# State-space mixer: two products kept in their PSUM banks, one state product moved, one weight split spread over two steps

## The edit

- The sum of `p_intra` and `x_skip` is written back into `p_intra`, where it was written to `y` in SBUF. The product with the gate reads it there and writes `y`. The next step's products into `p_intra` now wait for that product (`y_done`) where they waited for the sum (`y_sum`).
- The carried term is written back into `p_inter`, and added to `x_skip` from there. The next matmul into `p_inter` waits for that sum (`skip_sum`) where it waited for the carried term.
- The wait for the squares of two steps before (`sq_done`) moves from the carried term and the sum to the product with the gate, the one writer of `y` that is left.
- The state's product with its decay stands right behind the carried term's sum, where it stood behind taps and accumulation.
- The high and low parts of the B and C weights are made one in step 9 and one in step 10 of a group, both behind that step's `y` on VectorE, where both were made in step 9 ahead of it. The load that overwrites the first raw tile waits for the first split alone.

```diff
--- before.py
+++ after.py
@@ -1214,7 +1214,7 @@
 
                             unit = g * 2 + half + 1
                             if c < 4 and half:
-                                sp.wait_ge(front.bc_w_split, g * 2 + 4)
+                                sp.wait_ge(front.bc_w_split, g * 2 + 3 + c - 2)
                             else:
                                 sp.wait_ge(front.x_w_split, unit * UT + max(c - 3, 0))
                             front.to_raw(sp, d["w_x"][:, 1 - half], g, half, c - 2)
@@ -1309,7 +1309,7 @@
                             flip_y(*before)
                             if carries(c):
                                 pe.wait_ge(state_done, n_feeds(g, k))
-                                wait(pe, carried_done, n_carries(g, k))
+                                wait(pe, skip_sum, n_carries(g, k))
                                 pe.matmul(p_inter[:], BC[:, 1, cols], state[:].rearrange("p h e -> p (h e)"),
                                           start=True, stop=True).then_inc(inter_done, 1)
                             for i, e in convs:
@@ -1330,7 +1330,7 @@
 
                         pe.wait_ge(decay_done, s + 1)
                         pe.wait_ge(xdt_done, s + 1)
-                        wait(pe, y_sum, s)
+                        wait(pe, y_done, s)
                         for h in range(UNIT_HEADS):
                             m = pe.matmul(p_intra[:, h * HEAD_P:(h + 1) * HEAD_P], decay[:, k % 2, h], xdt[:, h],
                                           start=True, stop=True)
@@ -1542,13 +1542,12 @@
                         dve.wait_ge(skip_sum, n_carries(g, k) + 1)
                     else:
                         dve.wait_ge(xskip_done, s + 1)
-                    yk = y[:, k % 2]
-                    wait(dve, sq_done, s - 1)
-                    dve.tensor_tensor(yk, p_intra[:], xskip[:].rearrange("p h e -> p (h e)"),
+                    dve.tensor_tensor(p_intra[:], p_intra[:], xskip[:].rearrange("p h e -> p (h e)"),
                                       ALU.add).then_inc(y_sum, 1)
                     dve.wait_ge(sg_done, s + 1)
+                    wait(dve, sq_done, s - 1)
                     dve.wait_ge(y_sum, s + 1)
-                    dve.tensor_tensor(yk, yk, sg[:], ALU.mult).then_inc(y_done, 1)
+                    dve.tensor_tensor(y[:, k % 2], p_intra[:], sg[:], ALU.mult).then_inc(y_done, 1)
 
                 def group(g, first, last):
 
@@ -1585,13 +1584,15 @@
                             nc_ = n_carries(g, k)
                             dve.wait_ge(inter_done, nc_ + 1)
 
-                            wait(dve, sq_done, s - 1)
-                            carried = y[:, k % 2].rearrange("p (h e) -> p h e", h=UNIT_HEADS)
-                            dve.tensor_tensor(carried, p_inter[:].rearrange("p (h e) -> p h e", h=UNIT_HEADS),
-                                              over(exps[:, 0, c, mine], HEAD_P), ALU.mult).then_inc(carried_done, 1)
+                            carried = p_inter[:].rearrange("p (h e) -> p h e", h=UNIT_HEADS)
+                            dve.tensor_tensor(carried, carried, over(exps[:, 0, c, mine], HEAD_P),
+                                              ALU.mult).then_inc(carried_done, 1)
                             dve.wait_ge(carried_done, nc_ + 1)
                             dve.wait_ge(xskip_done, s + 1)
-                            dve.tensor_tensor(xskip[:], xskip[:], carried, ALU.add).then_inc(skip_sum, 1)
+                            dve.tensor_tensor(xskip[:], carried, xskip[:], ALU.add).then_inc(skip_sum, 1)
+                            if feeds(c):
+                                dve.tensor_tensor(state[:], state[:], over(exps[:, 2, c, mine], HEAD_P),
+                                                  ALU.mult).then_inc(state_steps, 1)
                         if not (first and k == 0) and before[1] >= CHUNKS:
                             mean_square(*before)
                         if k == STEPS - 1 and not last:
@@ -1617,9 +1618,6 @@
                         if 3 <= c < 3 + UT and not (last and half):
 
                             front.x_high_part(dve, g * 5 + 4 + 3 * half + (c - 3) // 2, c - 3)
-                        if k == CHUNKS + 1 and not last:
-                            for j in range(2):
-                                front.bc_high_part(dve, g * 5 + 6, j)
                         if c == 0:
                             out_low_part(g * 2 + half, half)
                         if feeds(c):
@@ -1627,8 +1625,6 @@
                             flat = state[:].rearrange("p h e -> p (h e)")
                             dve.wait_ge(st_done, nf + 1)
                             if carries(c):
-                                dve.tensor_tensor(state[:], state[:], over(exps[:, 2, c, mine], HEAD_P),
-                                                  ALU.mult).then_inc(state_steps, 1)
                                 per = SEQS * (CPS - 2)
                                 before_ = sum(feeds(i % CHUNKS) and carries(i % CHUNKS) for i in range(k))
                                 dve.wait_ge(state_steps, g * (2 * per) + before_ + 1)
@@ -1638,6 +1634,8 @@
                         make_y(g, k)
                         if summed and c == 0:
                             out_sum(*before)
+                        if half and c in (1, 2) and not last:
+                            front.bc_high_part(dve, g * 5 + 6, c - 1)
 
                 groups(dve, group)
                 y_low_part(GROUPS - 1, STEPS - 1)
@@ -1703,9 +1701,8 @@
                             inverse_rms(*before)
                         if 3 <= c < 3 + UT and not (last and half):
                             front.x_low_part(pool, g * 2 + half + 1, c - 3)
-                        if k == CHUNKS + 1 and not last:
-                            for j in range(2):
-                                front.bc_low_part(pool, g + 1, j)
+                        if half and c in (1, 2) and not last:
+                            front.bc_low_part(pool, g + 1, c - 1)
                         if c == CHUNKS - 1 and not (last and half):
 
                             pool.wait_ge(gate_done, s + 1)
```

## The program it belongs to

```python
def _ssd(x, A, Bm, Cm, Dp, dt, dt_bias):
    ...
    scores = jnp.einsum('bcihn,bcjhn->bcijh', Cc, Bc) * Ldec * dtc[:, :, None, :, :]
    y_intra = jnp.einsum('bcijh,bcjhp->bcihp', scores, xc)
    dlast = jnp.exp(cum[:, :, -1:, :] - cum)
    states = jnp.einsum('bcjh,bcjhn,bcjhp->bchpn', dtc * dlast, Bc, xc)
    cdec = jnp.exp(cum[:, :, -1, :])

    def step(s, inp):
        st, dc = inp
        return (dc[:, :, None, None] * s + st, s)
    ...
    y_inter = jnp.einsum('bcihn,bchpn->bcihp', Cc * jnp.exp(cum)[..., None], prev)
    y = (y_intra + y_inter).reshape(b, l, H, P) + Dp[None, None, :, None] * x
    return y
...
g = y * jax.nn.silu(gate)
gg = g.reshape(b, l, G, GS)
var = jnp.mean(gg * gg, axis=-1, keepdims=True)
g = (gg * jax.lax.rsqrt(var + EPS)).reshape(b, l, INTER) * norm_w
return g @ out_w.T
```

## Baseline

| what | value |
|---|---|
| time, median of 3 (lowest to highest) | 2201.43 us (2200.91 to 2201.49) |
| the profiled execution's own time | 2196.24 us |
| its span in the trace | 2194.2 us |
| TensorE matmul busy (share of the span) | 2069.0 us (94%) |
| VectorE busy | 1680.6 us (77%) |
| ScalarE busy | 1441.9 us (66%) |
| GpSimd busy | 1165.0 us (53%) |
| in 1045 to 1250 us, in the mixer: TensorE, VectorE, ScalarE, GpSimd busy | 201.34, 163.82, 149.07, 119.49 of 205 us |
| granted TensorE clock, mean | 0.982 |

### One profiled run, no edit

The page is one execution under the profiler, slowest core; times in us unless marked ns, Lnnn a source line. Parts: engine busy times, 40 slices in busy tenths (PEclk is TensorE's granted clock), DMA queues, the critical chain, the costliest instruction groups (busy, mean ns, idle before and its releaser), DMA issues. The chain is left out here.

```text
span 2194.2 us, 32403 instructions
## 1 busy us (share of the span) xinstructions
PE 2069.0 (94%) x10968; PEld 1617.7 (74%) x10968; DVE 1680.6 (77%) x2864; ACT 1441.9 (66%) x2823; POOL 1165.0 (53%) x976
## 2 busy tenths in 40 slices
PE   8899896899999999999999999999999999999868
PEld 4566575687778788777887788778777777787655
DVE  4777584878887888788778877886788688868766
ACT  2566524777777777867776778677867776768631
POOL 3554240556556565565565656564656565646531
PEclk9999997999999999999999999999999999999979
DMA  4000011312131212221322122212121221121111
GB/s 163 1 0 0 1 54 40 93 68 87 39 100 58 91 45 91 78 82 38 102 73 73 63 77 73 73 64 80 70 79 56 85 90 62 49 87 58 39 37 39
DMA packets 72194, 140.28 MB, mean 64 GB/s; under 512 B 34449, under 2 KB 35473, under 8 KB 67826
## 3 DMA queue, kind: packets, MB, share of 16 engines
q1 hardware_dynamic: 72050, 138.44, 19.1%
HBM read 134.74 MB, written 3.67 MB: 63 GB/s over the span
## 5 line engine op out<-in xcount | busy, mean ns | idle before, releaser
L92 PE MATMUL p_mix<-x_high,w_x 128*128 128x512 f32 x1024 | 382.3, 435 | 8.9 <-DVE conv L764 7.5
L92 PE MATMUL p_out<-w_out,yT 128*128 128x512 f32 x1536 | 379.7, 396 | 8.0 <-DVE yT L1513 5.8
L1696 POOL TENSOR_TENSOR wq_t<-wq_t,cb 128x1024 f32<-128x1024 f32 x128 | 331.7, 2592 | 79.1 <-DVE cb L1570 73.2
L764 DVE SCALAR_TENSOR_TENSOR conv<-p_mix,unit_small,conv 128x511 f32<-128x511 f32 (+2 forms) x384 | 286.8, 747 | 75.8 <-ACT conv L744 66.8
L92 PEld LDWEIGHTS p_out<-w_out,yT 128*128 128x128 f32 x1536 | 288.7, 190 | 74.3 <-DVE yT L1513 10.1
L92 PE MATMUL p_gate<-w_gate,x_high 128*128 128x512 f32 x1024 | 327.5, 401 | 0.2 <-ACT silu_gate L1406 0.2
L1398 ACT ACTIVATE wq_t<-wq_t,minus_cum 128x128 f32<-128x128 f32 x1024 | 313.9, 389 | 1.4
L92 PEld LDWEIGHTS p_mix<-x_high,w_x 128*128 128x128 f32 x1024 | 194.1, 190 | 71.4 <-issue 22.2
L1335 PEld LDWEIGHTS p_intra<-x_dt,wq_t 128*128 128x128 f32 x2048 | 241.0, 192 | 4.5 <-POOL wq_t L1696 2.2
L1335 PE MATMUL p_intra<-x_dt,wq_t 128*128 128x64 f32 x2048 | 242.8, 272 | 1.0 <-POOL wq_t L1696 1.0
L783 POOL TENSOR_TENSOR w_x<-w_raw_tiles,w_x 128x512 fp32r<-128x512 f32 x64 | 87.5, 1367 | 252.9 <-DVE w_x L772 249.6
(11 more groups left out here) (228 smaller groups left out, 4203.6 us busy)
## 6 DMA issues: line engine op xcount, KB each, us to landing
cum_all<-cum_rows SPq DMA_DIRECT2D x128, 512.0 KB, 3.7
w_staged<-in_w_gate SPq DMA_DIRECT2D x16, 1024.0 KB, 6.0
w_raw_tiles<-in_w_x SPq DMA_DIRECT2D x64, 256.0 KB, 3.0
w_staged<-in_w_out SPq DMA_DIRECT2D x16, 1024.0 KB, 4.9
w_raw_tiles<-in_w_bc SPq DMA_DIRECT2D x16, 256.0 KB, 2.7
x<-in_x SPq DMA_DIRECT2D x1, 2048.0 KB, 17.3
out<-z SPq DMA_DIRECT2D x8, 256.0 KB, 2.0
wqkv<-in_wqkv SPq DMA_DIRECT2D x4, 384.0 KB, 5.5
```

Of the source, the lines that this page charges most:

```text
L92: last = pe.matmul(dst, left[a](k), right[b](k), start=k == 0 and n_ == 0, stop=stop and k == tiles - 1 and n_ == 2)
L764: m = dve.scalar_tensor_tensor(self.conv[:, par, back:], self.p_mix[:, bank, 0:SEQ - back], w[:, TAPS - 1 - back:TAPS - back], self.conv[: ...
L1696: pool.tensor_tensor(decay[:, k % 2], decay[:, k % 2], cb[:, c].unsqueeze(1).to_broadcast([P, UNIT_HEADS, P]), ALU.mult).then_inc(decay_do ...
```

## Forecast, written ahead of the run

TensorE was taken to bound the mixer, busy in 201.34 of 205 us. From 2201.4 us, 13 us and 3 us gained and 1 us lost gave 2186 us, in 8 cases of 10 between 2177 and 2199 us.

## Measured

Run time stayed within half a per cent, down by 0.34%.

| | before | after |
|---|---|---|
| median of 8 (lowest to highest) | 2201.46 us (2193.93 to 2205.61) | 2193.82 us (2189.73 to 2197.12) |
| ratio to before, 95% interval | | 0.9966 (0.9954 to 0.9977) |
| span of the profiled execution | 2194.2 us | 2191.5 us |
| TensorE, VectorE, GpSimd busy | 2069.0, 1680.6, 1165.0 us | 2073.1, 1551.3, 1094.1 us |

The kernel is faster by 0.34%, some 7.6 us. VectorE was relieved of 129 us to get there.

What follows compares the result with a forecast made beforehand.

Steps and rivals of the forecast that it cites:

- 13 us gained on waits for y: Product with the gate at each half group's end, about 1 us shorter 15 times, removes about 13 of TensorE's 15.0 us.
- 3 us on the taps' bank: The bank comes free earlier as the sum and product ahead of it are shorter: 3 of 7.9 us of TensorE's waits.
- 1 us lost by the moved state product: The decay, now ahead of the taps in some steps, may push them later by a few tenths; counted as 1 us.
- The prediction's own way to slower: The decay, 1.10 us in 63 steps, delays taps and copies; 0.2 us each reaching TensorE, PSUM writes eating the gain: 2214 us.
- 15 waits: TensorE's waits for y in the mixer, up to 1.5 us each, 15.0 us in all, placed at each half group's end.
- The durations: VectorE's operations given a PSUM operand were all expected near 0.69 us, from 1.10 and 1.00 us in the mean.
- 80 us were counted: VectorE time saved by shorter products and sums: about 0.41 us x 125 and 0.32 us x 94, nearly all off the path.
- The weight split: The split of the B and C weights leaves a burst and has time to spare; no term in the sum.
- The waits swapped from y_sum to y_done and from carried_done to skip_sum: New waits cost nothing: TensorE has already waited for y_done when it flips y, and skip_sum is a step old.

## Review

### Why the kernel got faster by half of what was predicted

The prediction was 2186 us, from a sum of 13 us gained on waits for y, 3 us on the taps' bank, and 1 us lost by the moved state product. The direction was right, the gain just under half of the forecast (7.6 us of 15.4 us by the medians).

**The main cause of the measured outcome.** Parts of the change work against each other. Keeping the sums in PSUM alone took 12.0 us off the first seven groups (13.1 us off the mixer) and gave a ratio of 0.9935. The moved state product, together with the new weight split, then took half of it back through one step in sixteen: in step 10 of a group it starts beside GpSimd's masking of the decay and takes 2.20 us. With the product put back in that step alone it takes 0.68 us, the first seven groups fall from 1481.0 to 1467.7 us, and the kernel reaches 0.9904 of before, against 0.9966 with the change as it is.

**The step that failed: the price of the moved product.** The prediction counted 1 us for "a few tenths" on the taps, in all. With all state products put back the first seven groups are 12.5 us shorter than in the changed kernel. The prediction's own way to slower had the right instruction but spread its cost over all 63 steps; it fell on one step in each of seven groups. Four things were missed:

- An average hid the sizes. The mean of 1.10 us is made of 39 products of 0.68 or 0.69 us, 23 of 1.76 to 1.79 us and one of 1.53 us; what the product becomes at a new place depends on what GpSimd does there. Of the three products and sums that the change touches, and that had both inputs in SBUF, only this one kept them there, and it was moved next to GpSimd's longest operation.
- In step 10 VectorE has no slack from the carried term to y, so what stands there reaches the flip. Of 1.5 us more, 0.96 us became a wait for y at step 11.
- It stands ahead of the taps, so ScalarE's activation of the taps comes late too, and behind it the exponentials, the gate, the copies of yT and of x_tokens. Against the kernel with it put back in step 10, step 11 took 1.1 us and step 12 0.8 us longer in each of seven groups: (2.56 + 5.16) / 7 and (6.44 - 1.03) / 7.
- The parts were priced one by one, and they are not independent. With the old weight split the moved product costs only 2.3 us over seven groups (1474.6 to 1476.9 us), because it also leaves the chain ahead of y in step 9 and saves 1.1 us at step 10 each time. With the new split that saving has already been made.

**The gain of the shorter products: near in its sum, wrong in place, and so in part luck.** The prediction had 13 us from waits for y and 3 us from the taps' bank; with the sums in PSUM alone seven groups got 12.0 us shorter. But of the 15.0 us of waits for y only 8.4 us went, and of the waits for the taps' bank 1.8 us. The prediction put the waits for y at the end of each half group, and took 1.68 us for the gate product there. It took that at the end of the first half and 1.00 us at the end of the second. It did shrink to 0.69 us, and the intervals there moved by 0.03 and 0.06 us: no flip there waited for y before the change either. At the end of the first half y was ready at 1141.89 us, and TensorE was busy with the output product until it flipped y at 1142.05 us. The 15 waits were two in each of seven groups, of 1.5 and 0.5 us, at steps 10 and 11, and one of 0.8 us in the last group. "15 waits" and 16 half groups looked like a match; a look at where one wait stood would have shown it. The wait for the taps' bank stands in step 1, where it fell from 1.3 to 0.8 us and the interval by 0.27 us a group.

**The durations: right.** 0.69 us for each product with an operand in PSUM, and some 79 us less of VectorE in the two groups for which 80 us were counted. Writes to PSUM cost about 0.01 us more. VectorE's 129 us also have 15.5 us from the state product and 29 us from the decay's arguments (218.1 to 188.7 us), which the sum left out.

**The weight split: not neutral.** The prediction gave it nothing. On the sums in PSUM alone it gains 6.1 us over seven groups (1474.6 to 1468.5 us): the copies leave the chain ahead of y in step 9, and the state product there no longer meets GpSimd's split. Beside the moved product it costs 4.1 us (1476.9 to 1481.0 us). On the kernel before it costs 16.3 us. There the sum into x_skip has both inputs in SBUF and comes beside the masking in steps 10 and 11, where it takes 2.81 us each time (2.0 and 0.69 us before); some 2 of the 16.3 us go with a granted clock of 0.89 in step 12 of five groups (an estimate from those intervals, 15.38 to 15.57 us against 15.09 us at 1.00). Its sign depends on what meets GpSimd behind it.

**The waits swapped from y_sum to y_done and from carried_done to skip_sum: right.** TensorE shows no wait ahead of the products into p_inter or p_intra that they ended.

### What to carry to other kernels

Before moving a VectorE operation whose inputs both lie in SBUF, look at what GpSimd runs at the new place; give it one input in PSUM, or a place where GpSimd is idle, and judge it by its longest instances, not by its mean. Where an engine waits a known number of times, find the step of one such wait before crediting the saving to a place. Parts of one change that all move the same two engines are to be measured apart: here the same split changed seven groups by -6, +4 and +16 us and the same moved product by +2 and +12 us, by what stood around them. Measure such parts in pairs as well as alone: two parts that relieve the same wait save it once.

### What the runs showed of the hardware

A VectorE product or sum of 128x512 with both inputs in SBUF, started 0.14 or 0.75 us behind the start of GpSimd's masking, which reads SBUF, did not share with it but came behind it in the two cases measured here: the state product from 1395.21 us ended at 1397.41 us, 0.55 us after the masking's end at 1396.86 us, and the sum from 1405.28 us at 1408.09 us, 0.55 us after the masking's end at 1407.54 us. With GpSimd idle the product took 0.68 us, and the sum takes 0.69 us in most steps. With one input in PSUM the sum took 0.69 us inside the same masking. The Trainium skill, page "SBUF — State Buffer", section "Who interferes with whom", says that a VectorE instruction with two SBUF inputs contends with a GpSimd instruction that reads SBUF, that one with at most one, outside the 2-port performance modes, does not, and that issue order decides which of the two blocks; by that rule, the traces agree on all three. For the last, GpSimd's weight split from 1389.31 us, which started 0.17 us behind VectorE's 1.22 us argument operation, took 2.18 us where a split of the same shape has a mean of 1.28 us.

An in-place sum in a PSUM bank costs hardly more than one into SBUF (0.696 and 0.685 us).
